# A first stage rewritten: half vectors of sixteen heads in pairs of products, x laid out turned, row sums by token

### What is the reference?

```python
qkv = x @ qkv_w.T
q, k, v = jnp.split(qkv, 3, axis=-1)      # each reshaped to (8, 1024, 16 heads, 16)
q = _apply_rot(q, cos, sin)               # [x1*cos + x2*sin, -x1*sin + x2*cos], x1 and x2 the halves of a head
k = _apply_rot(k, cos, sin)
outs.append(_sdpa(q[:, :6], k[:, :6], v[:, :6], 1.0 / math.sqrt(16)))
outs.append(_hyp_attn(q[:, 6:10], k[:, 6:10], v[:, 6:10], curvature))   # needs sqrt(1/curv + sum(q*q)), the same of k
qn = q[:, 10:] / jnp.maximum(jnp.linalg.norm(q[:, 10:], axis=-1, keepdims=True), 1e-12)   # kn alike
outs.append(_sdpa(qn, kn, v[:, 10:], math.sqrt(16)))
x = _layernorm(x + y @ proj_w.T + proj_b)
x = _layernorm(x + experts(x))
```

### What does the change do?

- The weight's columns are laid out anew: a product makes the first half (eight of the sixteen dimensions) or the second half of the vectors of sixteen heads of q and k together. Two such products, in two PSUM slots, hold all that a rotation needs, and no swapped copy is formed. So a turn has four products of q and k, not eight.
- The tables have one cosine and one sine for each row. VectorE multiplies both halves by both and adds or subtracts across the pair.
- x comes from the host turned as well (`xt`) and is loaded into two buffers; the transposes on TensorE and their copies are gone.
- Squares are taken from the products in PSUM, ahead of the rotation. The row sums are formed by token: the squares are the stationary operand, `rowind` moves, and the result is a 128 x 64 tile. GpSimd clamps it and takes a Newton step, and one transpose turns the roots for the store.
- The high and middle parts stay on ScalarE, the rest after the high part on VectorE, the third parts go to GpSimd. Values are copied from PSUM by ScalarE.
- Constants are waited for one by one, `vt` is padded by GpSimd and not loaded, the loop over the batch is unrolled.
- The clearing of `xs` moves from the first stage into the first turn of attention. The loads of q and k in attention follow the new row order; one group has 18 loads and not 12.

```diff
--- before.py
+++ after.py
@@ -44,6 +44,10 @@
+RUNS = (((0, 0, HYP0, 4), (1, 4, HYP0, 4), (0, 8, 0, 6), (1, 14, 0, 2)),
+        ((0, 0, COS0, 6), (1, 6, COS0, 6), (1, 12, 2, 4)))
...
@@ project, block.sync @@
+            def load_x(b):
+                if b >= 2:
+                    sp.wait_ge(v_ready.sem, v_ready.at(b - 2, 3))
+                sp.dma_start(xT[:, b % 2], io["xt"][b].rearrange("(c p) t -> p c t", p=P)).then_inc(x_here[b % 2].sem, 16)
...
+            sp.dma_start(w[:, :, 0:C], io["w_qkv"][:, :, 0:C]).then_inc(w_first, 16)
             load_x(0)
+            sp.dma_start(kcurv[:], io["kcurv"]).then_inc(k_here, 16)
+            sp.dma_start(tabs[:, 0], io["tabs"][:, 0]).then_inc(tab_here[0], 16)
+            sp.dma_start(w[:, :, C:3 * C], io["w_qkv"][:, :, C:3 * C]).then_inc(w_other, 16)
+            sp.dma_start(tabs[:, 1], io["tabs"][:, 1]).then_inc(tab_here[1], 16)
+            for dst, name in ((ident, "ident"), (rcurv, "rcurv"), (rowind, "rowind"), (blk, "blk")):
+                sp.dma_start(dst[:], io[name]).then_inc(small, 16)
+            sp.dma_start(nhyp[:], io["nhyp"]).then_inc(w_other, 16)
...
@@ project, block.tensor @@
+            def product(b, k):
+                ps = slot[k]
+                for t in range(0, T, HB):
+                    if k == 3 and t and b:
+                        pe.wait_ge(t_rest.sem, t_rest.at(b - 1))
                     for c in range(CK):
+                        m = pe.matmul(ps[:, t:t + HB], w[:, c, k * P:(k + 1) * P], xT[:, b % 2, c, t:t + HB],
+                                      start=(c == 0), stop=(c == CK - 1))
+                m.then_inc(qk_ready.sem, 1)
+            def first_group(b):
+                pe.wait_ge(x_here[b % 2].sem, x_here[b % 2].at(b // 2))
+                if b:
+                    pe.wait_ge(v_copied.sem, v_copied.at(b - 1, 3))
+                product(b, 0)
+                if b:
+                    pe.wait_ge(rows_copied.sem, rows_copied.at(b - 1))
+                product(b, 1)
+            def second_group(b):
+                if b:
+                    pe.wait_ge(fac_max.sem, fac_max.at(b - 1))
+                product(b, 2)
+                product(b, 3)
+            def values(b, q):
+                if q == 0:
+                    pe.wait_ge(mul_done.sem, mul_done.at(b, 1))
+                elif q >= 2:
+                    pe.wait_ge(v_copied.sem, v_copied.at(b, q - 2))
+                for i in range(2):
+                    n = 2 * q + i
+                    for c in range(CK):
+                        m = pe.matmul(slot[0][:, (n % 4) * C:(n % 4 + 1) * C], xT[:, b % 2, c, n * P:(n + 1) * P],
+                                      w[:, c, 2 * C:3 * C], start=(c == 0), stop=(c == CK - 1))
+                m.then_inc(v_ready.sem, 1)
+            def row_sums(b):
                 pe.wait_ge(mul_done.sem, mul_done.at(b, 3))
+                pe.wait_ge(sq_ready.sem, sq_ready.at(b, 1))
+                out = slot[1][:, 0:NR].rearrange("p (r n) -> p n r", n=NT)
+                for n in range(NT):
+                    for half in range(2):
+                        m = pe.matmul(out[:, n], sq[:, half, n * P:(n + 1) * P], rowind[:],
+                                      start=(half == 0), stop=(half == 1))
+                m.then_inc(rows_ready.sem, 1)
+            def norms(b):
                 pe.wait_ge(mul_done.sem, mul_done.at(b, 5))
+                pe.wait_ge(sq_ready.sem, sq_ready.at(b, 3))
+                for t in range(0, T, HB):
+                    for half in range(2):
+                        m = pe.matmul(slot[2][:, t:t + HB], blk[:], sq[:, 2 + half, t:t + HB],
+                                      start=(half == 0), stop=(half == 1))
+                m.then_inc(norm_ready.sem, 1)
+            def turn_roots(b):
                 pe.wait_ge(mul_done.sem, mul_done.at(b, 7))
+                pe.wait_ge(rt_step.sem, rt_step.at(b, 4))
+                pe.transpose(slot[3][0:NR, HB:HB + P], rt[:], ident[:]).then_inc(t_turned.sem, 1)
+            first_group(0)
+            pe.wait_ge(w_other, 16 * 2)
+            for b in range(B):
+                second_group(b)
+                for q in range(4):
+                    values(b, q)
+                if b == 0:
+                    pe.wait_ge(small, 16 * NSMALL)
+                row_sums(b)
+                norms(b)
+                if b + 1 < B:
+                    first_group(b + 1)
+                turn_roots(b)
@@ project, block.scalar @@
+            def square(b, k):
+                act.wait_ge(qk_ready.sem, qk_ready.at(b, k))
+                if b:
+                    if k < 2:
+                        act.wait_ge(rows_ready.sem, rows_ready.at(b - 1))
+                    else:
+                        act.wait_ge(norm_ready.sem, norm_ready.at(b - 1))
+                act.activation(sq[:, k, :], slot[k][:], ACT.Square).then_inc(sq_ready.sem, 1)
...
+            def high(b, k):
+                if k < 2:
+                    act.wait_ge(rot_ready.sem, rot_ready.at(b, k))
+                else:
+                    act.wait_ge(scaled.sem, scaled.at(b, k - 2))
+                if b:
+                    act.wait_ge(parts_sent[k].sem, parts_sent[k].at(b - 1, len(RUNS[k // 2]) - 1))
+                act.activation(parts[:, k, 0, :], rot[:, k, :], ACT.Copy).then_inc(hi_ready.sem, 1)
+            def middle(b, k):
+                act.wait_ge(rest_ready.sem, rest_ready.at(b, k))
+                act.activation(parts[:, k, 1, :], rest[:, k, :], ACT.Copy).then_inc(mid_ready.sem, 1)
+            def copy_row_sums(b):
+                act.wait_ge(rows_ready.sem, rows_ready.at(b))
+                if b:
+                    act.wait_ge(rt_step.sem, rt_step.at(b - 1, 4))
+                act.activation(ra[:], slot[1][:, 0:NR], ACT.Copy).then_inc(rows_copied.sem, 1)
+            def row_roots(b):
+                act.wait_ge(ra_step.sem, ra_step.at(b, 2))
                 act.activation(rr[:], ra[:], ACT.Ln).then_inc(r_ln.sem, 1)
+                act.wait_ge(r_ln.sem, r_ln.at(b))
                 act.activation(rr[:], rr[:], ACT.Exp, scale=-0.5).then_inc(r_exp.sem, 1)
...
+            def high_roots(b):
+                act.wait_ge(t_turned.sem, t_turned.at(b))
+                if b:
+                    act.wait_ge(tp_sent.sem, tp_sent.at(b - 1))
+                act.activation(tp[:, 0, :], slot[3][0:NR, HB:HB + P], ACT.Copy).then_inc(t_hi.sem, 1)
+            def middle_roots(b):
+                act.wait_ge(t_rest.sem, t_rest.at(b))
+                act.activation(tp[:, 1, :], trest[:], ACT.Copy).then_inc(t_mid.sem, 1)
+            for b in range(B):
                 square(b, 0)
                 square(b, 1)
+                if b == 0:
+                    act.wait_ge(padded, 2)
+                else:
+                    high_roots(b - 1)
+                    high(b - 1, 2)
+                    high(b - 1, 3)
                 square(b, 2)
                 square(b, 3)
+                copy_values(b, 0)
+                copy_values(b, 1)
+                if b:
+                    middle_roots(b - 1)
+                high(b, 0)
+                copy_values(b, 2)
+                high(b, 1)
+                copy_values(b, 3)
+                if b:
+                    middle(b - 1, 2)
+                    middle(b - 1, 3)
+                copy_row_sums(b)
+                middle(b, 0)
+                row_roots(b)
+                middle(b, 1)
+                inverse_norms(b)
+            high_roots(B - 1)
+            high(B - 1, 2)
+            high(B - 1, 3)
+            middle_roots(B - 1)
+            middle(B - 1, 2)
+            middle(B - 1, 3)
         @block.vector
@@ project, block.vector @@
+            def multiply(b, k):
+                g, half = divmod(k, 2)
+                if b:
+                    dve.wait_ge(rot_ready.sem, rot_ready.at(b - 1, 2 * g + 1))
+                dve.wait_ge(sq_ready.sem, sq_ready.at(b, k))
+                for i in range(2):
+                    dve.tensor_tensor(prod[:, g, 2 * half + i, :], slot[k][:], tabs[:, g, i, :], ALU.mult) \
+                        .then_inc(mul_done.sem, 1)
+            def rotate(b, g):
+                if b:
+                    dve.wait_ge(rest_ready.sem, rest_ready.at(b - 1, 2 * g + 1))
+                dve.wait_ge(mul_done.sem, mul_done.at(b, 4 * g + 3))
+                dve.tensor_tensor(rot[:, 2 * g, :], prod[:, g, 0, :], prod[:, g, 3, :], ALU.add).then_inc(rot_ready.sem, 1)
+                dve.tensor_tensor(rot[:, 2 * g + 1, :], prod[:, g, 2, :], prod[:, g, 1, :], ALU.subtract) \
+                    .then_inc(rot_ready.sem, 1)
+            def leave_rest(b, k):
+                dve.wait_ge(hi_ready.sem, hi_ready.at(b, k))
+                if b:
+                    dve.wait_ge(lo_ready.sem, lo_ready.at(b - 1, k))
+                dve.tensor_tensor(rest[:, k, :], rot[:, k, :], parts[:, k, 0, :], ALU.subtract).then_inc(rest_ready.sem, 1)
...
+            def rest_of_roots(b):
```

(228 more changed lines are left out.)

302 lines of the change are left out of this document (79 added, 223 removed).

### What did one profiled run look like?

How to read it: one execution, slowest core, us unless ns; L and a number is a source line. 1 busy time by engine, 2 the same in 40 slices (tenths; PEclk the granted TensorE clock), 3 DMA queues, 4 the chain that set the end, 5 groups by cost and what they waited for, 6 DMA issues and landing times. The chain is left out here.

```text
span 2285.4 us, 40063 instructions
## 1 busy us (share of the span) xinstructions
PE 1799.4 (79%) x13330; PEld 960.5 (42%) x13330; DVE 1355.4 (59%) x3184; ACT 1417.4 (62%) x1400; POOL 714.8 (31%) x404
## 2 busy tenths in 40 slices
PE   6888888843887886896897797897788689646994
PEld 3344443421333443442443343443344344235894
DVE  4777676763654765765776585576576576550103
ACT  2333333322889887887888888888788788711110
POOL 0000000000434544544544544444454465520002
PEclk9999999976988997997998998998899799778997
DMA  5222233328044044125305405504404420109972
GB/s 192 89 106 107 110 111 111 111 100 167 11 76 67 11 67 116 26 38 105 66 8 96 105 2 94 106 10 85 113 11 68 111 51 25 52 35 353 352 277 67
DMA packets 88454, 217.45 MB, mean 95 GB/s; under 512 B 14112, under 2 KB 34848, under 8 KB 83936
## 3 DMA queue, kind: packets, MB, share of 16 engines
q1 hardware_dynamic: 79840, 184.74, 31.1%
q0 software_dynamic: 8448, 30.41, 4.2%
HBM read 146.52 MB, written 68.58 MB: 94 GB/s over the span
## 5 line engine op out<-in xcount | busy, mean ns | idle before, releaser
L1065 ACT ACTIVATE a_PT<-a_s 128x1024 f32<-128x1024 f32 (+3 forms) x576 | 459.6, 809 | 181.0 <-PE a_s L885 108.5
L882 PE MATMUL a_s<-a_Q,a_K 96*128 96x512 bf16 (+7 forms) x1152 | 335.7, 356 | 123.6 <-ACT a_PT L1065 78.0
L1261 DVE TENSOR_REDUCE a_mx<-a_w 128x1 f32<-128x512 f32 (+2 forms) x576 | 308.0, 551 | 55.3 <-PE a_w L910 42.3
L1143 POOL TENSOR_TENSOR a_Z<-a_Z,a_R 128x2182 f32<-128x2182 f32 x64 | 290.4, 4537 | 144.3 <-ACT a_R L1077 144.2
L897 PE MATMUL a_o<-a_PT,a_V 128*32 128x512 f32 (+3 forms) x2304 | 269.9, 543 | 77.8 <-ACT a_PT L1065 47.5
L1140 POOL TENSOR_TENSOR a_R<-a_Z 128x2182 f32<-128x2182 f32 x64 | 245.0, 3828 | 259.8 <-DVE a_Z L1253 196.7
L1253 DVE TENSOR_SCALAR_CACHE_REDUCE a_Z<-a_w 128x512 f32<-128x512 f32 (+7 forms) x384 | 202.6, 529 | 146.5 <-PE a_w L925 101.9
L245 PE MATMUL p_ps<-p_xT,p_w 128*128 128x512 f32 x512 | 243.6, 635 | 44.7 <-ACT p_xT L341 23.8
L942 PE MATMUL a_w<-a_ident,a_R 128*128 128x128 f32 (+1 forms) x1152 | 209.1, 309 | 24.9 <-POOL a_R L1150 13.8
L1307 DVE COPY a_PTh<-a_w 128x512 f32<-128x512 f32 (+1 forms) x256 | 157.7, 621 | 112.1 <-PE a_w L942 108.7
L910 PE MATMUL a_w<-a_K,a_Q 96*128 96x512 bf16 (+2 forms) x576 | 187.6, 333 | 34.5 <-DVE a_mx L1261 11.4
(11 more groups left out here) (161 smaller groups left out, 2799.7 us busy)
## 6 DMA issues: line engine op xcount, KB each, us to landing
e_w<-in_w SPq DMA_DIRECT2D x23, 2048.0 KB, 9.1
qk_parts<-p_parts SPq DMA_DIRECT2D x32, 768.0 KB, 3.5
a_Q<-qk_parts SPq DMA_DIRECT2D x144, 128.0 KB, 5.3
a_K<-qk_parts SPq DMA_DIRECT2D x144, 128.0 KB, 7.6
v_rows<-p_vt SPq DMA_DIRECT2D x8, 2048.0 KB, 7.7
a_V<-v_rows SPq DMA_DIRECT2D x32, 512.0 KB, 8.7
p_xin<-in_x SPq DMA_DIRECT2D x8, 1024.0 KB, 6.7
a_X<-in_x POOLq DMA_DIRECT2D x8, 1024.0 KB, 8.2
```

Of the source, the lines that this page charges most:

```text
L882: m = pe.matmul(sB[x % 2][:, i, 0:w], Kb[0:r, h, P * j:P * j + P], Qb[0:r, h, t0:t0 + w], start=True, stop=not diag)
L1065: act.activation(PT[:, u % 2, 2 * k:2 * k + 2, 0:w], sB[x % 2][:, :, 0:w], ACT.Exp, scale=scale_of(GROUPS[g][2 * k])).then_inc(prob.sem, 1)
L1143: pool.tensor_tensor(z, z, r, ALU.add).then_inc(z_sum.sem, 1)
L1261: dve.tensor_reduce(mx[:, pc, col:col + 1], wB[x % WB][:, 0:w], AX.X, ALU.max).then_inc(wide_free.sem, 1)
```

### How fast was the old version?

| what | value |
|---|---|
| time, median of three runs | 2297.45 us (2293.95 to 2306.44) |
| profiled execution, its own time | 2287.28 us |
| span of the profiled execution | 2285.4 us |
| PE busy | 1799.4 us (79%) |
| PEld busy | 960.5 us (42%) |
| ACT busy | 1417.4 us (62%) |
| DVE busy | 1355.4 us (59%) |
| POOL busy | 714.8 us (31%) |

### What was predicted before the run?

The prediction took TensorE to bound the first stage: eight turns save 8 x 23 = 184 us, the start some 14 us, attention loses 0 to 10 us, in sum minus 195 us. It forecast 2100 us, between 2068 and 2145.

### What happened to the run time?

The kernel now needs 10.1% less time.

| kernel | median us | ratio to the kernel before, 95% interval |
|---|---|---|
| before | 2298.49 (2293.95 to 2306.44) | |
| after | 2064.22 (2059.50 to 2079.92) | 0.8989 [0.8936, 0.9043] |

The change makes the kernel 234 us faster (medians of four executions each). The time lies just under the range of the prediction, and the gain is larger than forecast. The profiled execution after has a span of 2057.9 us (before 2285.4 us).

A forecast was written before the change was run, and what follows sets the result against it.

The forecast's parts named there:

- That step: First stage before: TensorE, busy about 49 of 57 us a turn, bounds it, with VectorE at 41 behind.
- The turn after: First stage after the change: 14.5 + 7 + 4.8 + 7 = 33 us a turn, 34 with some waits.
- The mis-sized term: Row sums in the new turn: 16 products with new stationary tiles, priced like the values, 7 us a turn.
- VectorE's and GpSimd's work fits beside TensorE's: New turn: VectorE about 25 us, GpSimd's four third parts about 2.1 us each; neither reaches 34 us.
- TensorE's waits: First stage: the 22.7 us wait for copies goes with the transposes; waits for p_fac and p_sq mostly go.
- The rival: First stage turn stays near 57 us, clearing and loads delay attention: about 2305 us; chances 0.02 within 0.5%, 0.02 slower.
- TensorE's first product starts: Start of the first stage: the first product, at 27 us before, comes some 14 us earlier with single waits.
- The tail: End of the first stage, ahead of attention: forecast to be alike, with no gain or loss given.
- Attention and all behind it: Attention gets 3 MB of clearing and six more loads a turn: 0 to 10 us lost.
- the old turn: First stage before the change: one turn taken as 57 us, from the profile.

### Why the gain came out larger than forecast

**The main cause.** The gain of 234 us comes from the turns of the first stage: by the profiled executions eight of them took 252.5 us and not 462.2 us. Before, VectorE set the turn; after, TensorE does, with half of its q and k products gone. The prediction said that TensorE bounds the first stage and VectorE follows behind. That step failed for the kernel before. In one turn of 58.4 us VectorE worked for 42.2 us and stood still for 14.8 us, of which 13.2 us went to handoffs to ScalarE, tiles that it passes out and needs back: 11.0 us for the parts (it subtracts the high part as soon as ScalarE has rounded it, and the middle part likewise, each time waiting 1.1 to 2.1 us) and 2.2 us for the roots. TensorE was busy longer, 49.2 us, but had 9 us idle. With half of the q and k products taken out of the kernel before and nothing else, it took 2274.83 us beside 2296.41 us, 1.1% less, and a turn still took 57.1 us. With only the third parts moved off VectorE, it took 2255.97 us.

**What the change did.** It took VectorE from 42 us to 23 us a turn (the four subtractions for the third parts gone, ten operations on 16 x 1024 rows replaced by two on 64 x 128, one clamp of the norms and the value copies gone), and it put other work between the two halves of the handoffs of the parts, so that the subtraction of the high part waits for nothing. Only then does TensorE set the turn, and only then does halving its products pay: with each product formed twice the changed kernel took 2155.95 us, so the halving is worth 92 us there, of 234 us in all, and 22 us in the kernel before.

**The turn after.** The prediction made it 34 us from TensorE's rows: products 14.5, values 7, norms 4.8, row sums 7, and some waits. TensorE does set it, so the sum is of the right kind. Six turns took 184.3 us, 30.7 us each. By the groups of all eight turns the products took 14.2 us (113.7 / 8), the values 7.1 and the norms 5.6. The mis-sized term is the row sums: 4.05 us (32.4 / 8) against 7, or 24 us in eight turns. They were priced like the values, which move 256 columns through each stationary tile; the row sums move 8, and a record of theirs comes every 0.127 us (32.4 us / 256) against 0.22 us (56.6 / 256).

**What held.** VectorE's and GpSimd's work fits beside TensorE's: 22.9 us of 30.7 for VectorE, 2.16 us for a third part on GpSimd against the estimate of 2.1. TensorE's waits went: 4 us are left in those 184. The rival, that VectorE, ScalarE and GpSimd would hand on in series and keep the turn near 57 us, did not come about; the third parts put back on VectorE in the new order gave 2061.93 us, the same time.

**Start, tail, attention.** TensorE's first product starts 17.1 us earlier (14 forecast). The tail, the time from TensorE's last work of the stage to attention's first product, was forecast alike and gave 4.1 us; it ends a different last step in the two kernels (row sums before, the transpose of the roots after). Attention and all behind it, forecast to lose up to 10 us, took 1758.3 us against 1754.8 us; that is less than the 20 us by which executions of the changed kernel differ, so no loss is shown. In sum, by the profiled executions, which lie 227.5 us apart where the medians lie 234 us apart: 209.7 + 17.1 + 4.1 - 3.5 = 227.4 us, against 184 + 14 - 3 = 195 us. Of the 32 us that were missed, about 20 us are the new turn (31.6 us on average over all eight, forecast 34), 6 us the old one (57.8 us on average, taken as 57), 4 us the tail and 3 us the start. The time lies 4 us under the range; the row sums, priced 24 us too dear, outweigh that by themselves.

**Where luck came in.** The prediction took the old turn as measured and the new one from TensorE's rows. That is sound where TensorE sets the new turn, whatever set the old one, so the wrong reading of the old turn did not show in the sum: the same change took VectorE's work and waits away. Had only the halving been on trial, the same reasoning would have forecast some 110 us and met 22.

**What stays open.** With half the products out and the third parts on GpSimd the turn of the kernel before is 51.1 us (2224.06 us in all); with its row operations on GpSimd too, 47.1 us (2207.14 us), where at most 42 us had been expected. The trace shows VectorE held up by GpSimd (additions of 1.75 us for 1.39) and some 5 us a turn of waiting for the first products behind the transposes of x. From there to the changed kernel are 16 us a turn and 143 of the 234 us. How these divide between x laid out turned, the smaller row tile, the interleaved order, the earlier start and the tail was not tried part by part.

### What carries over to other kernels?

The engine that bounds a loop is not always the busiest. Adding up each engine's work and waits over one turn does not find it either: here TensorE and VectorE both came to 57 us. Whom an engine waits for is a better sign (VectorE waited 1.1 us for TensorE, TensorE 7.6 us for VectorE and ScalarE), and taking the work out decides: without half of TensorE's q and k products the kernel was 1% faster. Work that is taken off an engine pays in full only when the engine that bounds the loop is relieved as well: the same halving gave 22 us in the kernel before and 92 us in the changed one. A handoff out and back need cost an engine no waiting when it has other work between the two: the subtraction that waited 45.2 us in seven turns waits for nothing after the change.

### What did the runs show of the hardware?

The clock behind the row sums. The timeline of TensorE in one turn of the changed kernel (start, duration) and the same time in slices of about 2 us (PE, PEld, DVE, ACT, POOL busy, PEclk, DMA share, GB/s):

```profile
208.14 7.07 PE L252 MATMUL p_ps<-p_w,p_xT 128*128 128x256 f32 x32
215.05 4.09 PE L263 MATMUL p_ps<-p_rowind,p_sq 128*128 128x8 f32 x32
218.99 6.60 PE L273 MATMUL p_ps<-p_sq,p_blk 128*128 128x512 f32 x8
225.43 7.03 PE L224 MATMUL p_ps<-p_xT,p_w 128*128 128x512 f32 x16
```

```profile
215.00:217.00 2.00, 2.00 (x20) 1.97 (x19) 2.00 (x3) 0.79 (x3) 0.00 (x0) 1.00 0.36 140
217.00:219.00 2.00, 2.00 (x17) 2.00 (x16) 2.00 (x3) 0.35 (x1) 0.00 (x0) 0.76 0.95 385
219.00:221.00 2.00, 2.00 (x4) 0.97 (x5) 1.97 (x3) 1.88 (x3) 0.00 (x0) 0.50 0.92 393
221.00:223.00 2.00, 2.00 (x4) 0.85 (x3) 2.00 (x3) 0.00 (x0) 1.89 (x2) 0.50 0.35 147
223.00:225.50 2.50, 2.50 (x5) 0.94 (x4) 1.61 (x2) 1.66 (x4) 2.33 (x3) 0.62 0.00 0
```

TensorE is never idle in these records, yet during the row sums, in which each stationary tile of 128 columns has 8 columns moved through it, the granted clock falls from 1.00 to 0.50, 1.2 GHz, and the norms behind them take 6.60 us. In the two of eight turns in which it stayed at 1.00, the norms took 3.68 us. The row sums alone do not decide it: with each product of q and k formed twice, the norms behind row sums of the same shape took 3.68 us in five of eight turns. What does decide it stays open. The Trainium skill ("TensorE: Matmul & The Clock Gate", What's actually happening) says that the clock has two levels and follows how busy the engine has been; the two levels agree with the rows. The fall costs a turn less than the 2.9 us that the norms lose: in the two turns without it TensorE waited 2.0 us for GpSimd's roots, and turns took 29.9 us against 31.1 us.

VectorE and GpSimd hold each other up. With GpSimd at a third part, a cast of VectorE took 2.46 us for 0.68 us. With the row operations of the kernel before on GpSimd too, additions of two SBUF tiles took 1.75 us on average for 1.23 us, while multiplications with one operand in PSUM stayed at 1.22 us. The other way round, two GpSimd operations on 128 x 64 tiles in the changed kernel (start, duration), the first while VectorE subtracts two SBUF tiles (from 222.07 us, for 2.55 us), the second while VectorE is idle:

```profile
223.62 1.22 POOL L557 TENSOR_SCALAR p_ra<-p_ra 128x64 f32<-128x64 f32 x1
...
229.90 0.24 POOL L570 TENSOR_SCALAR p_rt<-p_rt 128x64 f32<-128x64 f32 x1
```

The Trainium skill ("SBUF — State Buffer", SBUF: two separate sides) says that the two engines share a pair of ports that one of them holds for a whole instruction; these rows agree.
